# Attention scores from strips of 32 rows, each strip in its own PSUM bank

**Trace summary.** One profiled execution on the slowest core, in us unless ns is written; L12 is line 12 of the kernel. 1 busy time (PEld: TensorE's weight loads), 2 busy tenths in 40 slices (PEclk: granted clock), 3 DMA queues, 4 the chain that ended last, 5 costly groups with the idle time before them and its releaser, 6 DMA issues. The chain is left out here.

```text
span 10033.0 us, 148800 instructions
## 1 busy us (share of the span) xinstructions
PE 8031.5 (80%) x52176; PEld 6454.5 (64%) x52176; DVE 6661.1 (66%) x17818; ACT 4671.5 (47%) x11152; POOL 4194.1 (42%) x4246
## 2 busy tenths in 40 slices
PE   6778877888777887778877788777887778877788
PEld 5666756667566675666756667566675666756667
DVE  7666676666766667666676666766667666676666
ACT  4363453634436344363443635436344363443634
POOL 4444344443444434444344443444434444344443
PEclk8888978889788897888978889788897888978889
DMA  1000000000000000000000000000000000000000
GB/s 49 3 3 2 2 3 3 3 2 2 4 2 3 2 2 4 2 3 2 2 4 2 3 2 2 4 2 3 2 2 4 2 3 2 3 3 2 3 1 2
DMA packets 20045, 39.02 MB, mean 4 GB/s; under 512 B 3513, under 2 KB 14145, under 8 KB 18497
## 3 DMA queue, kind: packets, MB, share of 16 engines
q1 hardware_dynamic: 19264, 28.85, 0.9%
HBM read 24.65 MB, written 4.19 MB: 3 GB/s over the span
## 5 line engine op out<-in xcount | busy, mean ns | idle before, releaser
L1121 POOL TENSOR_TENSOR key_blocks<-big,shape_c 128x1024 f32<-128x1024 f32 (+3 forms) x576 | 1291.7, 2243 | 1895.5 <-ACT head_values L1024 1617.8
L1215 DVE SCALAR_TENSOR_TENSOR big<-bank,cols,big 128x127 f32<-128x127 f32 (+2 forms) x6144 | 1604.6, 340 | 441.6 <-ACT big L971 438.1
L1305 DVE TENSOR_REDUCE top_score<-bank 128x4 f32<-128x512 f32 (+1 forms) x1408 | 948.8, 680 | 1027.2 <-PE bank L692 1017.6
L692 PE MATMUL bank<-key_blocks,big 128*128 128x512 f32 (+1 forms) x2816 | 1480.6, 649 | 8.8 <-POOL key_blocks L1121 7.5
L1131 POOL TENSOR_TENSOR tanh_v<-tanh_v,big 128x512 f32<-128x512 f32 x768 | 976.5, 1271 | 1051.0 <-ACT tanh_v L982 747.2
L692 PEld LDWEIGHTS acc<-head_values,big 128*128 128x128 f32 (+1 forms) x11264 | 1359.7, 198 | 29.2 <-issue 16.0
L692 PE MATMUL acc<-head_values,big 128*128 128x64 f32 (+10 forms) x11264 | 1362.4, 277 | 9.1 <-DVE big L1316 5.6
L1031 ACT ACTIVATE big<-big 128x512 f32<-128x512 f32 (+1 forms) x1408 | 848.3, 622 | 509.4 <-DVE big L1297 507.8
L1099 POOL TENSOR_SCALAR rstd<-mv 128x1 f32<-128x1 f32 x640 | 150.5, 235 | 2116.0 <-DVE mv L1180 2110.3
L692 PE MATMUL bank<-x_in_T,in_w 128*128 128x128 f32 x4352 | 786.4, 341 | 292.6 <-DVE big L1215 228.1
L1132 POOL TENSOR_TENSOR big<-tanh_v,big 128x512 f32<-128x512 f32 x768 | 976.2, 1271 | 60.2
(11 more groups left out here) (151 smaller groups left out, 13606.8 us busy)
## 6 DMA issues: line engine op xcount, KB each, us to landing
x_in_T<-in_x_T SPq DMA_DIRECT2D x16, 256.0 KB, 2.8
x_N<-in_x SPq DMA_DIRECT2D x16, 256.0 KB, 3.5
out_x<-y SPq DMA_DIRECT2D x16, 256.0 KB, 2.3
ctx_T<-in_ctx_T SPq DMA_DIRECT2D x16, 240.0 KB, 2.4
in_w<-in_w_in SPq DMA_DIRECT2D x1, 2320.0 KB
up_w<-in_up SPq DMA_DIRECT2D x1, 2048.0 KB
misc_w<-in_misc SPq DMA_DIRECT2D x1, 1476.0 KB
edge_w<-in_edge SPq DMA_DIRECT2D x1, 1280.0 KB
```

What stands on the lines that cost most here:

```text
L692: return pe.matmul(o, lhsT, rhs, start=start, stop=stop, skip_group_check=True)
L1121: pool.tensor_tensor(key_blocks[:, o % 2, 0:a.heads, 0:a.keys], keys_T(s)[:, 0:a.keys].unsqueeze(1).to_broadcast(shape), const(f"heads{a.h ...
L1215: ins = dve.scalar_tensor_tensor(out=v[:, t, back:], in0=b[:, t * P:(t + 1) * P - back], scalar=col("taps", TAPS * ch + TAPS - 1 - back), ...
L1305: dve.tensor_reduce(top_score[:, s, 4 * j:4 * j + 4], banks[j], AX, ALU.max).then_inc(dve_step, 1)
```

**Old kernel.**

- time, median of 3 runs: 10,048.78 us (10,047.44 to 10,054.38)
- span of the profiled execution: 10,033.0 us
- TensorE, matmuls: 8,031.5 us busy, 80%
- TensorE, weight loads (beside the matmuls): 6,454.5 us, 64%
- VectorE: 6,661.1 us, 66%
- ScalarE: 4,671.5 us, 47%
- GpSimd: 4,194.1 us, 42%

**Reference program.**

```python
# L0 cross attention, 16 heads of 8; keys: 120, some masked
score = jnp.einsum('bhqd,bhkd->bhqk', qh, kh) / np.sqrt(HEAD_DIM)
score = jnp.where(kv_mask[:, None, None, :], score, -10000.0)
attn = jax.nn.softmax(score, axis=-1)
# L1 causal attention, 16 heads of 8: softmax over all 128 keys, then the lower triangle is kept
scores = jnp.einsum('bqhd,bkhd->bhqk', Q, K) / math.sqrt(HEAD_DIM)
alpha = jnp.where(causal, jax.nn.softmax(scores, axis=-1), 0)
# L1 cross attention (120 keys) and each of the six cells (128 keys): 8 heads of 16
a = jax.nn.softmax(jnp.einsum('bnhd,bmhd->bhnm', qh, kh) / sqrt(d), axis=-1)
```

**Change tried.** Scores use four strips of 32 rows (`STRIPS`), each strip with its own matmul and its own bank. A strip holds four heads of sixteen, or two heads of eight (`per`). `key_blocks` keeps only `per` copies of the keys: in a strip, copy m has the rows of the strip's m-th head and zeros elsewhere. All four banks are claimed before the first matmul. An attention of eight heads thus fills four banks with 256 columns each instead of two with 512, and VectorE takes four reductions and four subtractions of half the size. The mask's constant term of the first cross attention is laid out for each strip too. The table of durations that the plan is made from has new entries for the scores and the key blocks.

```diff
+STRIPS = 4
+        self.per = heads // STRIPS
     if kind == "scores":
         if what.quads == 4:
-            return ("pe", 0, 3.4), ("dve", 1.1, 4.7), ("act", 2.2, 3.4)
-        return ("pe", 0, 1.7), ("dve", 1.05, 2.4), ("act", 2.2, 1.1)
+            return ("pe", 0, 1.0), ("dve", 1.15, 5.3), ("act", 2.9, 3.7)
+        return ("pe", 0, 0.5), ("dve", 0.65, 3.3), ("act", 2.2, 1.2)
     if kind == "blocks":
-        return ("pool", 0, 3.4 if what.quads == 4 else 1.8),
+        return ("pool", 0, 1.3),
...
-                    at = max(at, released[len(released) - RING + k] - k * t / banks)
+                    at = max(at, released[len(released) - RING + k] - (0 if kind == "scores" else k * t / banks))
...
-        key_off = sb("key_off", [3, SLOTS, CTX], BF16)
-        fill_h = sb("fill_h", [3, P], BF16)
-        key_blocks = sb("key_blocks", [P, 2, 16, P])
+        key_off = sb("key_off", [P, SLOTS, CTX], BF16)
+        fill_h = sb("fill_h", [P, P], BF16)
+        key_blocks = sb("key_blocks", [P, 2, STRIPS, P])
...
-                        for j in range(a.quads):
-                            job = (kind, n, s, j)
-                            b = claim(job)
-                            pe.wait_ge(blocks_ready, o + 1)
-                            to = b[:, 0:4 * a.keys]
-                            ins = mm(to, queries_T(s), key_blocks[:, o % 2, 4 * j:4 * j + 4, 0:a.keys],
-                                     stop=(a is not CROSS0))
-                            if a is CROSS0:
-
-                                pe.wait_ge(mask_ready, 1)
-                                ins = mm(to, fill_h[:], key_off[:, s, :].unsqueeze(1).to_broadcast([3, 4, CTX]),
-                                         start=False)
-                            filled(ins, job)
+                        jobs = [(kind, n, s, j) for j in range(STRIPS)]
+                        banks = [claim(job) for job in jobs]
+                        pe.wait_ge(blocks_ready, o + 1)
+                        if a is CROSS0:
+                            pe.wait_ge(mask_ready, 1)
+                        width = P // STRIPS
+                        for j, job in enumerate(jobs):
+                            of = slice(width * j, width * j + width)
+                            ins = mm(banks[j][:, 0:a.per * a.keys], queries_T(s)[of, :],
+                                     key_blocks[of, o % 2, 0:a.per, 0:a.keys], stop=(a is not CROSS0))
+                            if a is not CROSS0:
+                                filled(ins, job)
+                        if a is CROSS0:
+                            for j, job in enumerate(jobs):
+                                of = slice(width * j, width * j + width)
+                                filled(mm(banks[j][:, 0:4 * a.keys], fill_h[of, :],
+                                          key_off[of, s, :].unsqueeze(1).to_broadcast([width, 4, CTX]), start=False),
+                                       job)
...
-                            wait_read(act, (kind, what.n, s, j))
+                            each = 4 // what.per
+                            for i in range(each * j, each * j + each):
+                                wait_read(act, (kind, what.n, s, i))
...
-                        shape = [P, a.heads, a.keys]
-                        pool.tensor_tensor(key_blocks[:, o % 2, 0:a.heads, 0:a.keys],
+                        shape = [P, a.per, a.keys]
+                        pool.tensor_tensor(key_blocks[:, o % 2, 0:a.per, 0:a.keys],
...
-                            m = top_score[:, s, 4 * j:4 * j + 4]
+                            h = a.per * j
+                            m = top_score[:, s, h:h + a.per]
...
-                        for j in range(a.quads):
-                            banks.append(arrived(dve, (kind, n, s, j))[:, 0:4 * a.keys].rearrange(
-                                "p (m t) -> p m t", m=4))
+                        for j in range(STRIPS):
+                            banks.append(arrived(dve, (kind, n, s, j))[:, 0:a.per * a.keys].rearrange(
+                                "p (m t) -> p m t", m=a.per))
```

More of the change, by code:

```diff
@@ L103 @@
 SHAPE_COLS = 0
-for _name, _n in (("ident", 128), ("tri", 128), ("onehot", 32), ("iota", 8), ("heads16", 16), ("heads8", 8), ("fill", 1)):
+for _name, _n in (("ident", 128), ("tri", 128), ("onehot", 32), ("iota", 8), ("quad16", 4), ("quad8", 4), ("fill", 1)):
     SHAPE[_name] = (SHAPE_COLS, _n)
@@ L253, in psum_jobs @@
         yield (kind, what.n, s)
-    elif kind in ("scores", "turn_p"):
+    elif kind == "scores":
+        for j in range(STRIPS):
+            yield (kind, what.n, s, j)
+    elif kind == "turn_p":
         for j in range(what.quads):
@@ L1087, in _ @@
                 pool.wait_ge(ctx_loaded, 32)
-                pool.tensor_scalar(key_off[:], mask_u8[0:3], -1.0, None, ALU.add).then_inc(mask_ready, 1)
+                pool.tensor_scalar(key_off[:], mask_u8[:], -1.0, None, ALU.add).then_inc(mask_ready, 1)
                 NORM_OF = {("mixer_out", None): "x1", ("project", CROSS0): "x2", ("experts_down", None): "x3",
@@ L1118, in _ @@
                             a2, s2 = next(k[1:] for k, v in BLOCKS.items() if v == o - 2)
-                            arrived(pool, ("scores", a2.n, s2, a2.quads - 1))
-                        shape = [P, a.heads, a.keys]
-                        pool.tensor_tensor(key_blocks[:, o % 2, 0:a.heads, 0:a.keys],
+                            arrived(pool, ("scores", a2.n, s2, STRIPS - 1))
+                        shape = [P, a.per, a.keys]
+                        pool.tensor_tensor(key_blocks[:, o % 2, 0:a.per, 0:a.keys],
                                            keys_T(s)[:, 0:a.keys].unsqueeze(1).to_broadcast(shape),
-                                           const(f"heads{a.heads}").unsqueeze(2).to_broadcast(shape),
+                                           const(f"quad{a.heads}")[:, 0:a.per].unsqueeze(2).to_broadcast(shape),
                                            ALU.mult).then_inc(blocks_ready, 1)
@@ L1157, in _ @@
                                       ALU.mult)
-            dve.tensor_copy(fill_h[:], shape_c[0:3, SHAPE["fill"][0]:SHAPE["fill"][0] + 1].to_broadcast([3, P]))
+            dve.tensor_copy(fill_h[:], const("fill").to_broadcast([P, P]))
             dve.tensor_scalar(colset("e1"), colset("e1"), 0.5, None, ALU.mult)
@@ L1294, in less_maximum @@
                         def less_maximum(j):
-                            m = top_score[:, s, 4 * j:4 * j + 4]
+                            h = a.per * j
+                            m = top_score[:, s, h:h + a.per]
                             dve.wait_ge(dve_step, first + j + 1)
                             read_out(dve.tensor_tensor(
-                                probs(s, j)[:, :, 0:a.keys], banks[j],
-                                m.unsqueeze(2).to_broadcast([P, 4, a.keys]), ALU.subtract), (kind, n, s, j))
-                        for j in range(a.quads):
-                            banks.append(arrived(dve, (kind, n, s, j))[:, 0:4 * a.keys].rearrange(
-                                "p (m t) -> p m t", m=4))
+                                probs(s, h // 4)[:, h % 4:h % 4 + a.per, 0:a.keys], banks[j],
+                                m.unsqueeze(2).to_broadcast([P, a.per, a.keys]), ALU.subtract), (kind, n, s, j))
+                        for j in range(STRIPS):
+                            banks.append(arrived(dve, (kind, n, s, j))[:, 0:a.per * a.keys].rearrange(
+                                "p (m t) -> p m t", m=a.per))
                             steps[0] += 1
-                            dve.tensor_reduce(top_score[:, s, 4 * j:4 * j + 4], banks[j], AX,
+                            dve.tensor_reduce(top_score[:, s, a.per * j:a.per * j + a.per], banks[j], AX,
                                               ALU.max).then_inc(dve_step, 1)
@@ L1308, in _ @@
                                 less_maximum(j - 1)
-                        less_maximum(a.quads - 1)
+                        less_maximum(STRIPS - 1)
                     elif kind == "turn_p" and a.causal:
@@ L1450, in _host_layout @@
     for i in range(3):
-        parts[i] = (np.array([rest], f).view(np.uint32) & np.uint32(0xFFFF0000)).view(f)
+        parts[i::32] = (np.array([rest], f).view(np.uint32) & np.uint32(0xFFFF0000)).view(f)
         rest = f(rest - parts[i, 0])
@@ L1455, in _host_layout @@
         onehot=(p[:, None] % M_HEADS) == np.arange(M_HEADS)[None, :], iota=np.broadcast_to(np.arange(8), (P, 8)),
-        heads16=p[:, None] // CROSS0.dh == np.arange(16)[None, :],
-        heads8=p[:, None] // CROSS1.dh == np.arange(8)[None, :], fill=parts)
+        quad16=p[:, None] // CROSS0.dh % 4 == np.arange(4)[None, :],
+        quad8=p[:, None] // CROSS1.dh % 2 == np.arange(4)[None, :], fill=parts)
     trips = lambda v: np.ascontiguousarray(v.reshape((TRIPS, SLOTS) + v.shape[1:]).swapaxes(1, 2))
```

**Effect.** Change in run time: +2.1%.

The changed kernel takes 10,251.7 us (10,239.1 to 10,256.2), against 10,048.1 us in the same session: a ratio of 1.0206, 95% interval 1.0191 to 1.022. It is slower by 2%. The profiled execution spans 10,253.4 us.

What follows compares the result with a forecast made beforehand. TensorE was taken as saturated in the cells and first cross attention; savings of 410, 130 and perhaps 100 us made 10,049 - 640, about 9,410 us, range 9,180 to 9,700.

Steps and rivals of the forecast that it cites:

- the sum: Whole kernel: savings of 410 us in the cells, 130 in the first cross attention, perhaps 100 in the causal attention; 640 off 10,049.
- the way to a slower end: Cells: four held banks and longer VectorE chain stall TensorE, clock falls, period 6.3 us, about 10,130 us; slower had chance 0.07.
- the causal attention, which the forecast had as a gain: Causal attention of sixteen heads: VectorE keeps its work; shorter key blocks and scores give perhaps 100 us.
- Strips of 32 rows overlap: Cells' scores: eight matmuls of 256 columns in four strips at 0.073 us each, 0.58 us instead of 1.88.
- The forecast for the cells: Six cells, four slots: period falls from 6.07 to 5.0 us; 1.07 us x 24 x 16 = 410 us saved.
- Up to the causal attention the forecast: First cross attention, TensorE saturated: each slot's scores fall from 4.3 to about 1.3 us; 130 of 190 us counted.
- The time of VectorE's instructions: VectorE's reductions and subtractions: about 1.06 ns an element and 145 ns fixed.
- What they add: Cells: two more reductions and two more subtractions add 0.6 us to VectorE's 3.33 us a period, making 3.9.

**Why the prediction was wrong.**

The forecast was 9,410 us, range 9,180 to 9,700, with a chance of 0.89 for faster. The kernel took 10,251.7 us instead of 10,048: slower by 2%.

The main cause is the order of the work, not the strips. The program plans the order of all engines from a table of durations and bank counts, and the change put new entries for the scores and the key blocks into that table. With the strips as they are and the old order put back, the kernel took 9,726.4 us, 3.3% less than before; with the old full-height matmuls in the new order it took 10,661.3 us, 6% more. So the strips gain 335 to 410 us and the new order costs 525 to 600.

**The step that failed: the order of the work was taken as unchanged.** The prediction added up savings stage by stage on the trace of before, as if every engine would go on in the order of that trace. The diff shows that it would not: `engine_times` has new numbers, the claim of banks in the plan has a new rule, and all instruction streams follow from it. That was not priced at all, neither in the sum nor as the way to a slower end. The place where it shows best is the cells: six attentions of eight heads one after the other, for each of the four sequences ("slots") of a trip, so 24 in a trip. In the old order with strips the cells of a trip run from 431 to 582 us after its start, from the fourth on in step, one every 5.82 us. In the new order they are spread from 415 to 613 us: the first slot enters the cells early, the last one is late (its first cross attention starts at 240 us of the trip instead of 218). Our reading is that for part of that stretch fewer slots are there to fill TensorE's gaps; no run measures that by itself. In the middle of the cells TensorE is busy for 133 of 160 us at a granted clock of 0.89; in the old order for 114 of 125 us at 1.00. Over the whole kernel, the new order adds 2,541.5 - 2,199.2 = 342 us of idle time of TensorE and 7,711.9 - 7,526.8 = 185 us of busy time for the same matmuls, beside a mean granted clock of 0.795 instead of 0.81: together the 527 us between the two spans.

**The way to a slower end was not what made the kernel slower, but it exists elsewhere.** It was to be four held banks and the longer VectorE chain, with 6.3 us a cell. With four banks, four reductions and four subtractions, but the old order, a cell took 5.82 us, and TensorE's waits in the cells were nearly all for ScalarE's eviction of the edges (10.2 us in 22 times over 125 us). In the cells the banks and VectorE's work cost nothing that shows. In the causal attention, which the forecast had as a gain, they do: where the scores of two slots follow each other, TensorE stands 3.32 us until VectorE has freed the banks, and such waits add up to 106.5 us over the kernel. The Trainium skill, "TensorEngine Tiling (Array Packing)", section "Gotcha 1: PSUM Pressure", says that row tiles write to different banks and so raise the pressure on PSUM. The trace agrees: the change holds four of six banks, and those 106.5 us are waits for a bank.

**Strips of 32 rows overlap: right.** In the cells the scores of one attention went from 1.88 to 0.71 us, with the same columns in all; 0.58 had been read from the mixer's 64-row pairs. The Trainium skill, "TensorE: Matmul & The Clock Gate", section "Why this matters for your kernels", gives 3.07 times for four tiles of 32 rows and 512 columns. For these 256 columns the trace has 1.88 / 0.71 = 2.6 times, somewhat less. For the 480 columns of the first cross attention it has four groups of 1.07 us become 1.09 in all, 3.9 times, more; about 1.3 had been expected.

**The terms of the sum, in the old order.** Here too the forecast was too low: 9,726.4 us lies just above its range. Averaged over the fifteen trips that the traces show from start to start, a trip fell from 625.0 to 605.9 us (19.1 x 16 = 306 us; the spans of the two profiled executions differ by 307), and that can be split at the first causal key blocks and at the first and last key blocks of the cells. The forecast for the cells was 1.07 us a cell and slot, 410 us; measured are 6.07 - 5.82 = 0.25 us, and over first to last cell 157.0 - 151.0 = 6.0 us a trip, 96 us in all. The term had TensorE saturated with the scores shortened by 1.2 us; but the matmuls behind them wait for an eviction of 1.16 us that the long scores had hidden, so that they start only 0.42 us earlier after the scores' start, and the rest of the period takes 0.16 us longer. Up to the causal attention the forecast was 130 us; the first causal key blocks start 285.4 us after the trip's start instead of 304.2, which is 18.8 x 16 = 301 us, not taken apart further. From there to the first cell the strips lose 143.4 - 138.2 = 5.2 us a trip, 83 us, where 100 us of gain had been expected; the waits for banks, 106.5 us, are of that size. The time of VectorE's instructions was sized well: 415 ns for a maximum over 256 elements in the old order and 417 in the new, against about 416 from the prediction's fit of 1.06 ns an element and 145 ns fixed. What they add was not: neighbouring instructions overlap in the trace, and in a period of the cells VectorE's busy time went from 3.33 to 3.50 us, not to 3.9.

**What stays open.** Which choice of the planner goes wrong was not found. With strips everywhere and the new entries for the first cross attention alone in the plan the kernel took 10,452.0 us, with those for all later attentions alone 10,303.0, with both 10,251.7. Either set upsets the order, at different places of the trip, and the effects do not add up. But the program held a warning before any run. By the planner's own table the last job of a trip ends at 560.0 us with the old entries and at 606.6 with the new ones, and at 603.5 and 598.7 with either part of them alone. The new order is thus bad by the plan's own reckoning, although the entries for the score matmuls and key blocks became shorter. The plan was changed in four places (durations of the scores, of the key blocks, the bank counts, the claim rule), and each of the fifteen mixes other than the old plan ends later, at 582.8 to 628.6 us; the shorter key blocks alone give 615.9. That fits fixed weights of the planner that suit the old table alone. It is not shown: other weights were not tried, and most of these mixes did not run on the chip.

**What to carry to other kernels.**

Where a table of costs decides the order, a change to the table is a change to every engine's program: look at the length of the new plan (here 606.6 us for a trip against 560.0), price the new order by itself, and run the new instructions in the old order before judging either. Look for the rhythm of a repeated stage (here GpSimd's key blocks every 6.07 us): in this case a broken rhythm with many small waits of different causes went with the order, and one wait repeated at the same place with an instruction. A saving on a saturated engine is worth only what its shortened work was not hiding; here 1.2 us of matmuls less gave 0.25 us.

**What the runs showed of the hardware.**

The mean granted clock fell with the strips in either order (0.850 to 0.81 in the old, 0.839 to 0.795 in the new), also where the kernel became faster (9,726.4 us at 0.81), so a lower mean clock did not by itself mean a slower kernel here. In the cells in step (strips in the old order), with TensorE busy for 114.2 of 125 us and waits of at most 0.8 us, the clock stayed at 1.00.
